# Table stage of a graph-attention kernel in 20 groups of 625 rows: four row buffers, five neighbouring rows a partition, interleaved root steps

## The diff under test

The table stage now runs in 20 groups of five rows a partition. A partition takes five neighbouring rows of `x`, so that each partition's part of a load is 5 KB in one piece, and each part of a store is five table rows in one piece. There are four load buffers (laid over the tiles `G[0]` and `G[1]`, which the gathers use later) and two for normalised rows. All loops of the stage are unrolled. On VectorE the statistics of the next group stand between the root steps of this one, and the root has 12 steps instead of 15 (three in each of the three iterations, not four). The preparation of the edge lists is spread over the groups, the six loads that only later stages need have a semaphore of their own, and the first loads for the second stage are issued ahead of the wait for the table's stores.

```diff
-                for g in range(2):
-                    move_rows(sp, xg[g], xrows[:, g * GRP:(g + 1) * GRP, :], x_ok[g])
+                def load_x(g):
+                    move_rows(sp, tab_x[g % 4], xparts[:, g], x_ok[g % 4])
+                load_x(0)
                 sp.dma_start(wext[0][:, :, 0:D], ...).then_inc(s_in, 16)
...
+                load_x(1)
+                sp.dma_start(dst_i, dst.rearrange("(p k) -> p k", p=ER)).then_inc(s_dst, 16)
+                load_x(2)
+                load_x(3)
                 for dst_t, v, n in ((bias[0], b1, P), (bias[1], b2, P), (gamma_b, gamma, NBLK), (beta_b, beta, NBLK)):
-                    sp.dma_start(dst_t[:], v.partition_broadcast(n)).then_inc(s_in, 16)
+                    sp.dma_start(dst_t[:], v.partition_broadcast(n)).then_inc(s_late, 16)
...
-            def table_group(g, half, q):
-                if not isinstance(g, int) or g < NG - 2:
-                    sp.wait_ge(x_norm, g + 1)
-                    move_rows(sp, xg[q], xrows[:, bass.ds(g * GRP + 2 * GRP, GRP), :], x_ok[q])
-                sp.wait_ge(h_copied, g * GRP + GRP)
-                move_rows(sp, tabrows[0][:, bass.ds(g * GRP, GRP), :], hout[q], tab_st[q])
-            ch.steps(NG, 2, 3, table_group)
-            sp.wait_ge(tab_st[0], 32 * ((NG + 1) // 2))
-            sp.wait_ge(tab_st[1], 32 * (NG // 2))
+                extra = {0: load_starts, 2: store_padded, 4: zero_tails, 6: load_next}
+                for g in range(NT):
+                    if g < NT - 4:
+                        sp.wait_ge(x_norm, g + 1)
+                        load_x(g + 4)
+                    sp.wait_ge(h_copied, (g + 1) * TB)
+                    move_rows(sp, tabparts[:, g], hout_p[g % 2][0:NBLK], tab_st[g % 2])
+                    if g in extra:
+                        extra[g]()
...
                     for b in range(2):
                         load_edges(b, b)
+                    if l == 0:
+                        for q in range(2):
+                            sp.wait_ge(tab_st[q], 16 * NT)
...
+            def root_step(i, q):
+                v, y, t, n = rs[:, 1, :], rs[:, 0, :], rs[:, 2, :], rs_i[:, 0, :]
...
+                if i % 3 == 0:
+                    return ch.do(vec.tensor_tensor(t, y, y, ALU.mult))
+                if i % 3 == 1:
+                    return ch.do(vec.scalar_tensor_tensor(t, t, -0.5, v, ALU.mult, ALU.mult))
+                return ch.do(vec.scalar_tensor_tensor(y, t, 1.5, y, ALU.add, ALU.mult))
...
+            extra = {2: to_float, 8: list_starts, 9: count_falls, STARTS_AT + 2: choose}
+            for g in range(NT):
+                q = g % 2
+                for i in range(12):
+                    if i % 3 == 0 and g < NT - 1:
+                        m = stat(g + 1, i // 3)
+                    ch.after(c)
+                    c = root_step(i, q)
+                if g < NT - 1:
+                    c_next = moments(g + 1, ch.do(stat(g + 1, TB - 1)))
+                ch.after(c)
+                if g >= 2:
+                    dve.wait_ge(xt_done, (g - 1) * TB)
+                for j in range(TB):
+                    m = vec.tensor_scalar(tab_xn[q][:, j, :], tab_x[g % 4][:, j, :], tab_mv[q][:, j, 0:1], rs[:, 0, j:j + 1], ALU.subtract, ALU.mult)
                 m.then_inc(x_norm, 1)
...
+                if g in extra:
+                    extra[g]()
+            dve.wait_ge(s_late, LATE_LOADS)
```

More of the change, by code:

```diff
@@ L37 @@
 GRP = 4
+TB = 5
 HEAD = 32
@@ L43 @@
 TOP_K = 2
+STARTS_AT = 12
 class Chain:
@@ L101, in build @@
     NG = NB // GRP
+    NT = NB // TB
     HW = D + HEADS
@@ L118, in build @@
     NTURN = (TG + TURN - 1) // TURN
-    assert KT == 2 and NB * NBLK == N and NG * GRP == NB and EC * ER == E and E >= CAP and NC * CE - E + 1 <= P and OV + 1 <= P
+    assert KT == 2 and NB * NBLK == N and NG * GRP == NB and NT * TB == NB and EC * ER == E and E >= CAP and NC * CE - E + 1 <= P and OV + 1 <= P
     def dram(name, shape, dt=F32):
@@ L185, in build @@
         next_f = over_g(2, 0, ER, EC)
-        falls = G[0][:].rearrange("p t n -> p (t n)")[0:ER, 0:EC]
+        falls = next_f
+        XW = TB * D
+        tab_x = [over_g(r, lo * XW, NBLK, XW).rearrange("p (j d) -> p j d", j=TB) for r, lo in ((0, 0), (0, 1), (0, 2), (1, 0))]
+        tab_xn = [over_g(1, lo * XW, NBLK, XW).rearrange("p (j d) -> p j d", j=TB) for lo in (1, 2)]
         n_falls = sb("n_falls", [ER, 1])
@@ L192, in build @@
         xng = [xng_all[:, q] for q in range(2)]
[L194 to L197, removed]
+        stats_p = sb("stats", [P, TB, 6])
+        mv_p = sb("mv", [P, TB, 2])
+        rs_p = sb("rs", [P, 6, TB])
+        rs_ip = sb("rs_i", [P, 2, TB], I32)
+        tab_stats = [stats_p[0:NBLK], sb("tab_stats", [NBLK, TB, 6])[:]]
+        tab_mv = [mv_p[0:NBLK], sb("tab_mv", [NBLK, TB, 2])[:]]
         stats, mv, rs, rs_i = stats_p[0:NBLK], mv_p[0:NBLK], rs_p[0:NBLK], rs_ip[0:NBLK]
@@ L200, in build @@
         xT = [a[:, :, 0:NBLK] for a in hT]
-        hout_p = [sb(f"hout{q}", [P, GRP, HWX]) for q in range(2)]
+        hout_p = [sb(f"hout{q}", [P, TB, HWX]) for q in range(2)]
         hout = [a[0:NBLK] for a in hout_p]
@@ L304, in build @@
             "s_dst", "s_dstf", "s_pad", "s_firsts", "s_zero", "s_st", "s_stT", "s_starts"))
-        x_ok = [sem(f"x_ok{q}") for q in range(2)]
+        x_ok = [sem(f"x_ok{i}") for i in range(4)]
+        s_late = sem("s_late")
         x_norm, xt_done, xt_copied, h_done, h_copied = (sem(n) for n in ("x_norm", "xt_done", "xt_copied", "h_done", "h_copied"))
@@ L338, in build @@
         tabrows = [t[0:N].rearrange("(b p) d -> p b d", p=NBLK) for t in tables]
-        SETUP_LOADS = 16 * (2 + 4 + 4 + 2)
+        xparts = x.rearrange("(g p j) d -> p g j d", p=NBLK, j=TB)
+        tabparts = tables[0][0:N].rearrange("(g p j) d -> p g j d", p=NBLK, j=TB)
+        SETUP_LOADS = 16 * (2 + 4)
+        LATE_LOADS = 16 * (4 + 2)
         def rsqrt(ch, eps_var, n, r, ri):
@@ L366, in _ @@
             with nc.allow_non_contiguous_dma(reason="attention vectors and samples, one element a row"):
-                for g in range(2):
-                    move_rows(sp, xg[g], xrows[:, g * GRP:(g + 1) * GRP, :], x_ok[g])
+                def load_x(g):
+                    move_rows(sp, tab_x[g % 4], xparts[:, g], x_ok[g % 4])
+                load_x(0)
                 sp.dma_start(wext[0][:, :, 0:D], W1.rearrange("(t p) n -> p t n", p=P)).then_inc(s_in, 16)
-                sp.dma_start(wext[1][:, :, 0:D], W2.rearrange("(t p) n -> p t n", p=P)).then_inc(s_in, 16)
@@ L371, in _ @@
                 for i, a in enumerate((as1, ad1, as2, ad2)):
                     sp.dma_start(att[:, i, :], a.rearrange("o (t h) c -> (o h c) t", t=KT)).then_inc(s_in, 16)
-                for dst_t, v, n in ((bias[0], b1, P), (bias[1], b2, P), (gamma_b, gamma, NBLK), (beta_b, beta, NBLK)):
-                    sp.dma_start(dst_t[:], v.partition_broadcast(n)).then_inc(s_in, 16)
-                sp.dma_start(wr_sb[:], Wr.rearrange("(t p) n -> p t n", p=P)).then_inc(s_in, 16)
-                sp.dma_start(rt[:, 0, :], br.rearrange("(a n) -> a n", a=1)).then_inc(s_in, 16)
@@ L377, in _ @@
[L377 to L393, removed]
@@ L394, in _ @@
-                sp.dma_start(next_f, dpad[bass.ds(OV + 2, E)].rearrange("(p k) -> p k", p=ER)).then_inc(s_next, 16)
-            def table_group(g, half, q):
-                if not isinstance(g, int) or g < NG - 2:
-                    sp.wait_ge(x_norm, g + 1)
-                    move_rows(sp, xg[q], xrows[:, bass.ds(g * GRP + 2 * GRP, GRP), :], x_ok[q])
-                sp.wait_ge(h_copied, g * GRP + GRP)
-                move_rows(sp, tabrows[0][:, bass.ds(g * GRP, GRP), :], hout[q], tab_st[q])
@@ L403, in _ @@
-            ch.steps(NG, 2, 3, table_group)
-            sp.wait_ge(tab_st[0], 32 * ((NG + 1) // 2))
-            sp.wait_ge(tab_st[1], 32 * (NG // 2))
+                sp.dma_start(wext[1][:, :, 0:D], W2.rearrange("(t p) n -> p t n", p=P)).then_inc(s_in, 16)
+                load_x(1)
+                sp.dma_start(dst_i, dst.rearrange("(p k) -> p k", p=ER)).then_inc(s_dst, 16)
+                load_x(2)
+                load_x(3)
+                for dst_t, v, n in ((bias[0], b1, P), (bias[1], b2, P), (gamma_b, gamma, NBLK), (beta_b, beta, NBLK)):
+                    sp.dma_start(dst_t[:], v.partition_broadcast(n)).then_inc(s_late, 16)
@@ new lines, in _, with load_starts @@
+                sp.dma_start(wr_sb[:], Wr.rearrange("(t p) n -> p t n", p=P)).then_inc(s_late, 16)
+                sp.dma_start(rt[:, 0, :], br.rearrange("(a n) -> a n", a=1)).then_inc(s_late, 16)
+                def load_starts():
+                    sp.dma_start(firsts_i[:, 0, :], bass.AP(dst.tensor, dst.offset, [[E, 1], [CE, NC]])).then_inc(s_firsts, 16)
+                    sp.dma_start(firsts_i[:, 1, 1:NC], bass.AP(dst.tensor, dst.offset + (CE - OV - 1), [[E, 1], [CE, NC - 1]])).then_inc(s_firsts, 16)
```

(136 more changed lines are left out.)

## The computation

```python
def _layernorm(x, axis=-1, eps=1e-05):
    m = jnp.mean(x, axis=axis, keepdims=True)
    v = jnp.var(x, axis=axis, keepdims=True)
    return (x - m) / jnp.sqrt(v + eps)
...
h = (x @ W).reshape(n_nodes, Hh, Cc)              # the first table: h, a_src, a_dst of every node
a_src = (h * att_src).sum(-1)
a_dst = (h * att_dst).sum(-1)
alpha = leaky_relu(a_src[src] + a_dst[dst])       # gathered by edge
...
x = x + _L0_gnn_ref(_layernorm(x, axis=-1), edge_index, W1, ..., n)
x = x + _L0_ffn_ref(_layernorm(x, axis=-1)[None], ...)[0]
```

## Baseline

| what | before |
|---|---|
| time, median of 3 runs | 5358.56 us (5353.06 to 5360.36) |
| time of the profiled execution | 5356.71 us |
| its span | 5354.7 us |
| TensorE, VectorE, GpSimd busy | 73%, 75%, 67% of the span |
| chain that ended last | POOL 49%, issue 30%, DVE 9%, PE 6%, DMA 4% |
| GpSimd gathers (L576) | 3392, 3226.8 us busy, 1318.8 us idle before them, of which 1267.5 us "issue" |
| GpSimd busy in the first three of 40 slices | 0, 0 and 7 tenths |

### Profiler output for the unedited kernel

The page is one execution under the profiler, slowest core; times in us unless marked ns, Lnnn a source line. Parts: engine busy times, 40 slices in busy tenths (PEclk is TensorE's granted clock), DMA queues, the critical chain, the costliest instruction groups (busy, mean ns, idle before and its releaser), DMA issues.

```text
span 5354.7 us, 106404 instructions
## 1 busy us (share of the span) xinstructions
PE 3918.5 (73%) x27129; PEld 3087.0 (58%) x27129; DVE 4035.5 (75%) x19356; ACT 1597.6 (30%) x3181; POOL 3570.6 (67%) x3629
## 2 busy tenths in 40 slices
PE   5567777777777777775777777777777777588887
PEld 4455555555555555554555555555555555477776
DVE  5667777777777777766888888888888888556656
ACT  2323323323333333322222222222222222233333
POOL 0077777777777777767777777777777777244453
PEclk8778888887887888886777777777777777799898
DMA  4444444444444444434555555555555555222332
GB/s 129 116 120 124 121 123 123 121 124 122 122 123 123 122 123 123 122 101 125 140 143 143 140 142 144 138 144 143 140 143 143 139 143 141 75 67 61 77 77 54
DMA packets 424028, 648.49 MB, mean 121 GB/s; under 512 B 134116, under 2 KB 314236, under 8 KB 423667
## 3 DMA queue, kind: packets, MB, share of 16 engines
q0 software_dynamic: 162816, 458.71, 33.4%
q1 hardware_dynamic: 260887, 186.89, 12.7%
HBM read 562.02 MB, written 84.24 MB: 121 GB/s over the span
## 4 chain that ended last, share of the span: by engine, by line
POOL 49%; issue 30%; DVE 9%; PE 6%; DMA 4%; ACT 1%; SPq 1%; DVEq 0%; POOLq 0%; ACTq 0%
POOL G L576 44%; POOL hid_lo L603 4%; PE p_acc L756 3%; DMA G<-table,src_w 2%; DMA xg<-in_x 1%; DVE G L1363 1%; ACT hs L944 1%; DVE x L1231 1%; POOL x_lo L598 1%; DVE rs L1145 1%; PE p_st L683 1%; DMA src_w<-spad 1%; DVE onehot_b L1161 1%; PE p_st L837 0%; PE p_rows L723 0%
## 5 line engine op out<-in xcount | busy, mean ns | idle before, releaser
L576 POOL DMA_INDIRECT G<-table,src_w x3392 | 3226.8, 951 | 1318.8 <-issue 1267.5
L756 PE MATMUL p_acc<-G,onehot 128*128 128x265 f32 x6784 | 2196.3, 486 | 119.5 <-DVE G L1363 110.9
L756 PEld LDWEIGHTS p_acc<-G,onehot 128*128 128x128 f32 x6784 | 1604.4, 245 | 497.9 <-DVE G L1363 117.2
L1363 DVE TENSOR_TENSOR G<-G,p_h 128x512 f32<-128x512 f32 x1696 | 1086.3, 677 | 16.4 <-DVE x L1231 10.5
L1161 DVE TENSOR_SCALAR onehot_b<-node_iota_b,dloc 128x128 bf16<-128x128 bf16 x3392 | 740.1, 260 | 0.1
L683 PE MATMUL p_st<-ident_b,onehot_b 128*128 128x128 bf16 x3392 | 307.3, 243 | 516.2 <-DVE onehot_b L1161 516.2
L927 ACT COPY hT<-p_xt 128x256 f32<-128x256 f32 x212 | 78.9, 372 | 1880.1 <-PE p_xt L707 1880.1
L683 PEld LDWEIGHTS p_st<-ident_b,onehot_b 128*128 128x128 bf16 x3392 | 224.4, 108 | 623.2 <-issue 320.7
L903 ACT COPY onehotT<-p_st 128x1024 bf16<-128x1024 bf16 x424 | 426.8, 1007 | 372.4 <-PE p_st L683 371.0
L694 PE MATMUL p_expand<-parts_q,onehotT 128*128 128x8 bf16 x10176 | 338.2, 168 | 207.3 <-ACT onehotT L903 207.3
L694 PEld LDWEIGHTS p_expand<-parts_q,onehotT 128*128 128x128 bf16 x10176 | 313.0, 103 | 233.7 <-ACT onehotT L903 225.8
(11 more groups left out here) (246 smaller groups left out, 6617.2 us busy)
## 6 DMA issues: line engine op xcount, KB each, us to landing
G<-table,src_w POOLq DMA_INDIRECT x3392
hself<-table SPq DMA_DIRECT2D x212, 132.0 KB, 2.6
table<-hout SPq DMA_DIRECT2D x106, 132.0 KB, 2.7
x_d<-x SPq DMA_DIRECT2D x106, 128.0 KB
xn_d<-xn SPq DMA_DIRECT2D x106, 128.0 KB
xT_d<-hT SPq DMA_DIRECT2D x106, 128.0 KB, 3.6
xres<-in_x SPq DMA_DIRECT2D x105, 128.0 KB, 2.5
G<-xT_d SPq DMA_DIRECT2D x25, 500.0 KB
```

The costliest lines, as they stand in the source:

```text
L576: pool.indirect_dma_start(out=G[r][:, t, 0:HWX], out_offset=None, in_=tables[l], in_offset=bass.IndirectOffsetOnAxis(ap=src_w[q][:, t:t + ...
L756: m = pe.matmul(p_acc[q][:, 0:GW], onehot[q][:, t, :], G[r][:, t, :], start=(t == 0), stop=(t == T - 1))
L1363: vec.tensor_tensor(hv, hv, p_weight[:, t0:t1, :].unsqueeze(3).to_broadcast([P, 2, HEADS, C]), ALU.mult).then_inc(s["prod_ok"], 1)
```

## Forecast, written ahead of the run

Gathers bound almost all of the kernel, so table-stage savings count one for one: first gather at about 169 us, some 84 us earlier, less 4 us for joints, expecting 80. Forecast 5279 us, 5262 to 5316 for 8 in 10.

## Measured

The kernel now needs 1.7% less time.

The changed kernel takes 5265.14 us (median; 5260.76 to 5266.8) against 5358.73 us before, measured beside it: 93.6 us less, ratio 0.9826, 95% interval 0.9809 to 0.9843. In the profiled executions the first gather starts at 160.87 us instead of 253.36 us, 92.5 us earlier. So the gain lies in the table stage.

A forecast was written before the change was run, and what follows sets the result against it.

The forecast's parts named there:

- A ring with too few buffers: Old table stage: load, VectorE, TensorE and store wait in turn, VectorE's statistics 55 us for loads; four buffers end this.
- VectorE sets the pace at 6.5 us a group: New table stage: statistics 1.8, normalising 1.7, root steps 2.3, aggregation about 0.6 us; 130 us for 20 groups.
- predicted to stay just behind: TensorE in the table stage: 1.11 us a block, 5.6 us a group, so slightly behind VectorE.
- the sum: Time to the first gather: 13 + 4 + 140 + 6 + 4 + 2 = about 169 us, some 84 us earlier.
- 12 us from the last normalising to the first gather: End of the table stage: five blocks 6 us, a store about 4, then 2 in the sum.
- A further 4 us in it: Second term of the sum to the first gather, 4 us between the start and VectorE's 140, given without a name.
- the earlier start: Start of the table stage: first statistics at about 13 us instead of 16.64, with six loads fewer ahead.
- the work on the edge lists: Table stage: lists, falls and choice stay on VectorE, an estimated 10 us.
- Loads and stores share a limit: Rival, table stage: load and store in turn take about 7.8 us a group, 26 us more; no separate chance given.
- The 5370 us: Kernel time if loads and stores slow each other to over 10.5 us a group and the whole gain goes.

## Afterwards

### Why the prediction was right, and where its steps were not

**Main cause.** The kernel took 5265.14 us, inside the predicted 5262 to 5316 and 14 us under the likeliest 5279. The gain is what the table stage gave up: the first gather, which needs the whole table, starts 92.5 us earlier (253.36 to 160.87 us), and the time fell by 93.6 us. About half of it is VectorE's wait for loads: the old kernel with four load buffers as its only change had its first gather 45.2 us earlier and took 5313.81 us. The other half, 47.3 us, is less work of VectorE for the same table, in fewer groups with fewer root steps, and a set-up that lets it start earlier and wait less; of these only the three root steps fewer, 12.1 us, were measured by themselves.

**"A ring with too few buffers": half right.** The prediction said that load, VectorE, TensorE and store formed a ring with too few buffers. There was a ring: two groups of 500 rows in 16.15 us (mean of ten turns) where VectorE needs 6.38 for one. But with two buffers kept and only the store of a group issued behind the next load instead of ahead of it, the group took the same 6.38 us, the first gather came 33.0 us earlier and the kernel took 5323.17 us. The ring was long because the load waited in SyncE's queue for a store, that store for the last block of its group, and that block stood on TensorE behind the turning of the first block of the next group: 4.6 us from a free buffer (139.4 us) to its load (143.99 us). What the two further buffers bring beyond the order is a shorter stall at the start, 9.4 us instead of 22.1. The Trainium skill, "Perfetto Trace Analysis", section Identifying Performance Opportunities, says that the same gap repeating on the engine that should be saturated can mean too few buffers. The trace had that gap (3.1 to 3.6 us before every second group's statistics), and here it meant an order.

**More buffers were needed by the change itself.** With two buffers the changed kernel took 5443.19 us, 84 us more than the old one. Statistics ahead of the root ask for the next group's rows before this group's buffer is given back, which leaves one group in each turn of 15.7 us; 3.7 us of that turn is again the load's wait behind a store. How two buffers would do with the load ahead of the store was not run.

**"VectorE sets the pace at 6.5 us a group": mis-sized.** Where it waited for nothing, the interleaved group took 5.61 us: 3.66 for statistics and root steps (64.13 to 67.79 us; predicted 1.8 and 2.3), 0.36 for aggregation (predicted 0.6) and 1.59 for normalising (predicted 1.7). A statistics instruction between chained steps cost 0.20 us, not 0.35. TensorE, 1.11 us a block and predicted to stay just behind, was the pace of the second half, at 5.54 us a group: busy 58.94 of 59.10 us.

**What the sum missed on the other side.** It had no waits in the first half. There VectorE waited 9.0 us for three loads that stand behind set-up transfers in SyncE's queue, and 1.6 us for the edge list. And it had 12 us from the last normalising to the first gather, where 14.8 were measured (146.03 to 160.87), as TensorE was still behind. TensorE needs 110.8 us for 100 blocks at 1.11 us each and took 134.3 (20.53 to 154.87 us). So the sum of 169 us for the first gather came as near to 160.87 as it did partly by luck: it had 17.8 us too many for the 20 groups (130 against 112.2) and 13.4 too few for waits and the end. A further 4 us in it is not named, and no run shows it. Right were the earlier start (13 us predicted for the first statistics, 12.58 measured) and the work on the edge lists (10 us predicted, 9.9 measured).

**Interleaving gave nothing.** With the statistics put back to the head of each group, the group took 6.28 us and the first gather came at 160.78 us, the same as in the changed kernel. A longer chain that needs its rows later waits for no load; a shorter one that needs them earlier waits 10.6 us, ends only 1.9 us before the other, and TensorE, then 9.2 us behind it instead of 7.1, takes these back. The same holds for the rows: with rows 125 apart instead of five neighbours a partition, the first gather came at 159.33 us.

**Which part gave what.** From 253.36 us: four load buffers 45.2 (208.18 measured with them alone). From there to 172.84, the first gather with groups of 625 rows, the new set-up order and neighbouring rows, but statistics first and 15 root steps: 35.3 us. Of these, by the traces, about 22 are fewer groups (25 of 6.38 us against 20 of 6.87), 9.4 a wait for rows near the start (the fifth group's) that is gone and about 5 the earlier start (17.42 to 12.77 us). This split is an estimate from rows, no run isolated its parts, and they add up to about 1 us too much. Three root steps fewer gave 12.1 us, to 160.78. Interleaving and neighbouring rows, nothing.

**"Loads and stores share a limit": did not come.** The prediction feared 7.8 us a group if the load and the store of a group go in turn; the group took 5.54 us, and the transfers kept up, at up to 256 GB/s in a 20 us stretch. (The 5370 us that it gave for 10.5 us a group does not follow from its own sum, by which that pace only cancels the gain, at 5359 us.) The Trainium skill, "Perfetto Trace Analysis", section DMA Optimizations, says that transfers under 2 KB carry notable overhead. The traces agree in kind, for pieces of a larger transfer: 1 KB pieces took 0.74 of the transfer engines' time where 5 KB pieces took 0.69, at 216 and 217 GB/s. But VectorE waited no longer for loads (8.7 us with the small pieces, 9.0 with the large), and the kernel's time did not show it.

**Left open.** The second layer, which the change does not touch, took 2198.8 us before and 2205.7 after. In the old kernel with four buffers or with the later store it took 2199 to 2200 us, in the variants of the changed kernel 2204 and, with statistics first and 15 root steps, 2218.2. Its cause is not known. The first layer, 2163.8 us from first gather to the next layer's and 2159.8 after, gave back part of that.

### What to carry to other kernels

Before buying buffers, look at what stands between a buffer's release and its next load in the issuing queue: here putting one store behind one load gave 33.0 us of the 45.2 that two more buffers gave. Where work of the next group is moved ahead into this group's chain, it needs the next buffer earlier, so look at its buffers along with it; its own gain may be nothing if the loads come no earlier and another engine (here TensorE at 5.54 us a group) is close behind. With a small fixed chain in every group, fewer chained steps are worth their full time as long as that chain sets the pace: 3 steps x 0.2 us x 20 groups = 12 us, as measured with the statistics first. Fewer and larger groups should save in the same way, by the traces about 22 us here, but no run showed it alone.

### What the runs showed of the hardware

- An independent instruction on VectorE starts before the chained step ahead of it has ended (15.49 us, the step running from 15.41 for 0.17 us), so 0.35 us of statistics cost 0.20 between chained steps.
- TensorE's granted clock was 0.81 from 58.7 to 206 us of the old stage, where it waited for VectorE in every turn, and 0.97 from 95.9 to 155 us of the new, where it was busy 58.94 of 59.10 us (1.0 is 2.4 GHz, 0.5 is 1.2 GHz). In the run with two buffers, the four matmul records of a block right behind a wait took 1.77 us, against 0.89 in the unbroken row.
- 1 KB pieces (1,056 bytes in the stores) took 0.74 of the transfer engines' time at 216 GB/s, 5 KB pieces 0.69 at 217 GB/s.
